# Level tables written by transfers instead of expanded by GpSimd, tiles innermost, in an attention and expert kernel

### Which function is being tuned?

```python
# x: (8, 1024, 128); H = 8 heads, LV = 12 levels; level of (t, s): 0 if t == s, l if t - s in [2^(l-1), 2^l)
h = layernorm(x)
q, k, v = h @ Wq.T, h @ Wk.T, h @ Wv.T            # per head, 128 wide
g   = -softplus(h @ Wg.T + bg)                     # decay, one per head and token
lam = softplus(h @ Wdl.T + Lparam)                 # 12 level weights per head and token
G   = cumsum(g, axis=time)
A   = (q @ k.T / sqrt(128)) * exp(G[t] - G[s]) * lam[t, level(t - s)]     # for s <= t, else 0
y   = (A @ v) @ Wo.T + h
x   = x + layernorm(y) * ln_g + ln_b
x   = x + sum over the two best experts of gate * (layernorm(x) @ We.T + be)
```

### What was edited?

The tables `ra` and `rb` are no longer expanded. They are set to zero once, and transfers write the nonzero places of each head straight into them, one transfer for each q: 8 for `ra` and 16 for `rb`, where four transfers brought `ea` and `eb`. So that what one descriptor writes is a run of eight tiles (16 bytes), the tile is the innermost index in the scratch tensors, in the tables, in the products' operands and in PSUM, where the exponentials now read one tile with a stride. Rows of the masks are put in the new order of partitions. The tables of head n+3 are asked for when the level products of head n+1 are done. The first head's come partly over ScalarE's queue. The token applies of later batches go from GpSimd to ScalarE, and the other places in the lists shift.

```diff
-        ea = [sb(f"ea{k}", [P, P], F16) for k in range(2)]
-        eb = [sb(f"eb{k}", [KB, NC * NTB], F16) for k in range(2)]
-        ra = [sb(f"ra{k}", [P, NC, NTA, TA], F16) for k in range(2)]
-        rb = [sb(f"rb{k}", [KB, NC, NTB, TB], F16) for k in range(2)]
+        ra = [sb(f"ra{k}", [P, NTA, TA, NC], F16) for k in range(2)]
+        rb = [sb(f"rb{k}", [KB, NTB, TB, NC], F16) for k in range(2)]
...
+        def load_ra(eng, n, qs):
+            b, h = divmod(n, H)
+            for q in qs:
+                eng.dma_start(ra[n % 2][q * 2 * LOW:(q + 1) * 2 * LOW, :, q, :],
+                              ea_dram[b, h * LOW:(h + 1) * LOW, :, q * T // TA:(q + 1) * T // TA]
+                              .rearrange("l r (t i) -> (l r) t i", i=NC)).then_inc(ra_in[n % 2], 16)
+
+        def load_rb(eng, n, qs):
+            b, h = divmod(n, H)
+            for q in qs:
+                eng.dma_start(rb[n % 2][q * 2 * HIGH:(q + 1) * 2 * HIGH, :, q, :],
+                              eb_dram[b, h * HIGH:(h + 1) * HIGH, :, q * T // TB:(q + 1) * T // TB]
+                              .rearrange("l r (t i) -> (l r) t i", i=NC)).then_inc(rb_in[n % 2], 16)
...
-                def load_e(n):
+                def load_levels(n):
                     if n >= 2:
-                        sp.wait_ge(rb_ready, n - 1)
+                        sp.wait_ge(l_mm, NU * (n - 1))
                     sp.wait_ge(t["stored"], EL * (n // H + 1))
-                    for part in range(2):
-                        load_e_part(sp, n, part)
+                    load_ra(sp, n, range(TA))
+                    load_rb(sp, n, range(TB))
...
-                for n in range(2):
-                    load_e_part(sp, n, 1)
+                sp.wait_ge(zeroed, 4)
+                load_ra(sp, 0, range(TA))
+                load_rb(sp, 0, range(HALF_B, TB))
+                load_ra(sp, 1, range(TA))
...
-                    if n + 4 < NH:
-                        load_e(n + 4)
+                    if n + 3 < NH:
+                        load_levels(n + 3)
...
-                def expand_a(n):
-                    k = n % 2
-                    pool.wait_ge(e_in[k], E_IN * (n // 2 + 1))
-                    if n >= 2:
-                        pool.wait_ge(l_mm, NU * (n - 1))
-                    pool.tensor_tensor(ra[k][:, :, :, :].rearrange("p i n q -> p (i n) q"),
-                                       ea[k][:, :, None].broadcast_to([P, P, TA]),
-                                       c("dma")[:, None, :].broadcast_to([P, P, TA]), ALU.mult).then_inc(ra_ready, 1)
...
+                for k in range(2):
+                    pool.memset(ra[k][:, :, :, :], 0.0).then_inc(zeroed, 1)
+                    pool.memset(rb[k][:, :, :, :], 0.0).then_inc(zeroed, 1)
...
                     for d, i0, cnt in UNITS[u]:
+                        l_tiles = l_ps[:, :, slot * HF:(slot + cnt) * HF].rearrange("p f (c i) -> p f c i", i=cnt)
+                        slot += cnt
                         for i in range(i0, i0 + cnt):
...
                                 last = act.activation(
                                     w[k][:, W_AT[j] + dd, :].rearrange("p (f c) -> p f c", f=2),
-                                    l_ps[:, :, slot * HF:(slot + 1) * HF], ACT.Exp,
+                                    l_tiles[:, :, :, i - i0], ACT.Exp,
                                     bias=bias[b % 2][:, h, BIAS_AT[dd] + j:BIAS_AT[dd] + j + 1])
...
                     if u == 0:
-                        pe.wait_ge(ra_ready, n + 1)
+                        pe.wait_ge(ra_in[k], RA_IN * (n // 2 + 1))
                     if u == 1:
-                        pe.wait_ge(rb_ready, n + 1)
+                        pe.wait_ge(rb_in[k], RB_IN * (n // 2 + 1))
...
                         if d <= 1:
                             for tb in range(NTA):
                                 f, at = divmod(tb * TA, HF)
-                                last = mm(f, l_bank[f][:, :, at:at + TA], m(f"ma{d}")[:, tb * P:(tb + 1) * P],
-                                          ra[k][:, i0:i0 + cnt, tb, :])
+                                last = mm(f, l_bank[f][:, at:at + TA, :], m(f"ma{d}")[:, tb * P:(tb + 1) * P],
+                                          ra[k][:, tb, :, i0:i0 + cnt])
```

More of the change, by code:

```diff
@@ L69 @@
 for _name, _n in (("ma0", NTA * P), ("ma1", NTA * P), ("mb1", NTB * P), ("mb2", NTB * P), ("mb4", NTB * P),
-                  ("m9", P), ("m10", P), ("ident", P), ("tri", P), ("suf", P), ("dma", TA), ("dmb", TB),
-                  ("first", E), ("neg", P)):
+                  ("m9", P), ("m10", P), ("ident", P), ("tri", P), ("suf", P), ("first", E), ("neg", P)):
     CONST[_name] = (_at, _at + _n)
@@ L91, in put @@
         out[:a.shape[0], lo:hi] = a
-    l_a, q_a = (row // TA % LOW)[:, None, None], (row % TA)[:, None, None]
+    l_a, q_a = (row // 2 % LOW)[:, None, None], (row // (2 * LOW))[:, None, None]
     t_a = np.arange(NTA)[None, :, None] * TA + q_a
@@ L99, in constants @@
     rb = np.arange(KB)
-    l_b, q_b = (rb // TB % HIGH + LOW)[:, None, None], (rb % TB)[:, None, None]
+    l_b, q_b = (rb // 2 % HIGH + LOW)[:, None, None], (rb // (2 * HIGH))[:, None, None]
     t_b = np.arange(NTB)[None, :, None] * TB + q_b
@@ L109, in constants @@
     put("suf", row[:, None] > row[None, :])
-    put("dma", (row % TA)[:, None] == np.arange(TA)[None, :])
-    put("dmb", (rb % TB)[:, None] == np.arange(TB)[None, :])
     out[:, CONST["first"][0]:CONST["first"][1]] = E - np.arange(E)
@@ L119, in program @@
     n_dram = nc.dram_tensor("n_scratch", [H // 2, P, 2, 2, P], F32, kind="Internal").ap()
-    ea_dram = nc.dram_tensor("ea_scratch", [B, 2, H * LOW, T], F16, kind="Internal").ap()
-    eb_dram = nc.dram_tensor("eb_scratch", [B, 2, H * HIGH, T], F16, kind="Internal").ap()
+    ea_dram = nc.dram_tensor("ea_scratch", [B, H * LOW, 2, T], F16, kind="Internal").ap()
+    eb_dram = nc.dram_tensor("eb_scratch", [B, H * HIGH, 2, T], F16, kind="Internal").ap()
     with ExitStack() as outer:
@@ L129, in program @@
         negm = sb("negm", [P, P], BF16)
-        identb = sb("identb", [P, P], BF16)
+        identb = sb("identb", [P, P, NC], BF16)
         identr = sb("identr", [P, P], F32R)
@@ L165 @@
 NE_ROWS = NLV * H
+HALF_B = TB // 2
 NGATE = 18
@@ L169 @@
 U_AT = {0: 0, 3: 1, 5: 2, 7: 3, 10: 4}
[L170 to L178, removed]
[4 rows of a table removed]
[L183 to L189, removed]
[4 rows of a table removed]
@@ L194 @@
[L194 to L201, removed]
+Q_AT = {5: 0, 20: 1}
@@ new lines @@
+V_AT = {11: 0, 27: 1, 40: 2, 46: 3}
+Q_OUT = {12: 0, 22: 1}
+V_HIGH = {9: 0, 27: 1, 39: 2, 45: 3}
+V_LOW = {17: 0, 33: 1, 41: 2, 51: 3}
+PE_MORE = {13: [('Y', 0)], 21: [('Y', 1)], 94: [('T', 0)], 110: [('Z', 0)], 122: [('T', 1)], 125: [('X', 0)],
[4 rows of a table added]
+DVE_MORE = {5: [('t_stat', 0), ('t_stat', 1)], 16: [('t_stat', 2)], 17: [('o', 1), ('stat1', 0)],
+            25: [('t_stat', 3)], 29: [('stat1', 2), ('stat1', 3)], 32: [('stat1', 1)], 36: [('mean1', 0)],
+            37: [('t_mean', 0)], 77: [('stat2', 1)], 89: [('stat2', 0)], 92: [('stat2', 3)], 93: [('stat2', 2)],
+            100: [('mean2', 0)], 105: [('t_low', 0)], 121: [('z', 0), ('t_low', 1)], 132: [('x_low', 0)],
+            141: [('z', 1), ('x_low', 1)], 145: [('gate', 0)], 148: [('gate', 1)], 169: [('gate', 2), ('gate', 3)],
+            173: [('softplus', 0), ('softplus', 1)], 177: [('guard', 0)], 181: [('sums', 0)], 189: [('decay', 0)],
+            196: [('log', 0)], 197: [('up', 0), ('log', 1)], 205: [('l_low', 0)], 224: [('l_low', 1)],
[3 rows of a table added]
@@ L202 @@
+ACT_MORE = {12: [('y', 0)], 26: [('y', 1)], 52: [('t_apply', 2)], 62: [('t_apply', 1)], 72: [('t_apply', 0)],
+            89: [('t_apply', 3)], 100: [('t_high', 0)], 121: [('t_high', 1), ('x_high', 0)], 129: [('x_high', 1)],
+            141: [('abs', 0)], 145: [('exp', 0), ('num', 0)], 165: [('ln', 0)], 186: [('lnl', 0)],
+            196: [('l_high', 0)], 210: [('l_high', 1)]}
+POOL_MORE = {29: [('xb', 0)], 32: [('dev1', 0)], 36: [('xb', 1), ('apply1', 1)], 37: [('t_dev', 0)],
[3 rows of a table added]
 TOKEN_PIECES = ("T", "Z", "G", "EL")
@@ L341, in main_stage @@
         s_cat, s_rows, s_fwg, s_wes, s_wetc = (sem(n) for n in ("s_cat", "s_rows", "s_fwg", "s_wes", "s_wetc"))
-        e_in, m_in = ([sem(f"{n}{k}") for k in range(2)] for n in ("e_in", "m_in"))
-        ra_ready, rb_ready, l_mm, w_done = sem("ra_ready"), sem("rb_ready"), sem("l_mm"), sem("w_done")
+        ra_in, rb_in, m_in = ([sem(f"{n}{k}") for k in range(2)] for n in ("ra_in", "rb_in", "m_in"))
+        l_mm, w_done, zeroed = sem("l_mm"), sem("w_done"), sem("zeroed")
         s_mm, a_done, a_hi_done, a_lo_done = sem("s_mm"), sem("a_done"), sem("a_hi_done"), sem("a_lo_done")
@@ L352, in main_stage @@
         out_done = [sem(f"out_done{f}") for f in range(2)]
-        E_IN, EL = 4 * 16, 4 * 16
+        RA_IN, RB_IN, EL = TA * 16, TB * 16, 4 * 16
         lng = rows[:, NLOG:NLOG + P]
```

(42 more changed lines are left out.)

### What did one profiled run look like?

The page is one execution under the profiler, slowest core; times in us unless marked ns, Lnnn a source line. Parts: engine busy times, 40 slices in busy tenths (PEclk is TensorE's granted clock), DMA queues, the critical chain, the costliest instruction groups (busy, mean ns, idle before and its releaser), DMA issues.

```text
span 1606.1 us, 29807 instructions
## 1 busy us (share of the span) xinstructions
PE 1456.4 (91%) x10678; PEld 1210.6 (75%) x10678; DVE 1030.0 (64%) x2466; ACT 1141.3 (71%) x3299; POOL 1143.1 (71%) x1067
## 2 busy tenths in 40 slices
PE   5799997899989999899989999899998999989975
PEld 5588886778867887777877788678786887878853
DVE  5457565676657766586655866467674676647665
ACT  2689886786768767686766967678676886867631
POOL 1486779766896678956798667975679666896570
PEclk8799999999999999999999999999999999999987
DMA  5200100010100101001010010001010000100000
GB/s 176 64 18 16 39 28 15 10 37 20 36 15 7 38 22 36 13 15 42 10 35 13 25 36 20 23 16 35 23 36 12 10 26 19 36 16 28 8 8 13
DMA packets 80332, 44.01 MB, mean 27 GB/s; under 512 B 21832, under 2 KB 78522, under 8 KB 80058
## 3 DMA queue, kind: packets, MB, share of 16 engines
q1 hardware_dynamic: 79484, 41.83, 9.2%
q10 hardware_dynamic: 702, 0.29, 0.1%
HBM read 32.39 MB, written 9.18 MB: 26 GB/s over the span
## 4 chain that ended last, share of the span: by engine, by line
PE 55%; POOL 18%; DVE 12%; ACT 9%; issue 4%; DMA 1%; ACTq 0%; SPq 0%; POOLq 0%; DVEq 0%
PE o_ps L1320 15%; PE l_ps L1251 7%; PE s_ps L1235 6%; POOL a_lo L596 6%; PE s_ps L1237 6%; PE s_ps L1236 6%; PE aux L1235 4%; ACT w_all L714 4%; PE aux L1236 4%; PE aux L1237 4%; DVE a_all L912 2%; ACT a_hi L737 2%; POOL ra L581 2%; POOL e_rs L602 1%; POOL yx L441 1%
## 5 line engine op out<-in xcount | busy, mean ns | idle before, releaser
L596 POOL TENSOR_TENSOR a_lo<-a_all,a_hi 128x512 fp32r<-128x512 f32 (+2 forms) x640 | 709.1, 1125 | 323.9 <-ACT a_hi L737 322.7
L912 DVE TENSOR_TENSOR a_all<-s_ps,w_all 128x512 f32<-128x512 f32 (+3 forms) x768 | 422.6, 554 | 488.4 <-PE s_ps L1237 476.3
L714 ACT ACTIVATE w_all<-l_ps,bias 128x128 f32<-128x128 f32 x2304 | 628.5, 386 | 58.1 <-PE l_ps L1251 57.5
L737 ACT ACTIVATE a_hi<-a_all 128x512 fp32r<-128x512 f32 (+2 forms) x640 | 364.0, 591 | 254.8 <-DVE a_all L912 251.5
L1320 PE MATMUL o_ps<-a_hi,v_all 128*128 128x512 f32 (+2 forms) x1280 | 472.1, 373 | 56.9 <-POOL a_lo L596 56.8
L1320 PEld LDWEIGHTS o_ps<-a_hi,v_all 128*128 128x128 f32 x1280 | 243.9, 191 | 110.5 <-POOL a_lo L596 72.5
L1235 PE MATMUL s_ps<-q_hi,xt_hi 128*128 128x512 f32 (+3 forms) x768 | 290.4, 378 | 2.5 <-DVE a_all L912 2.5
L1236 PE MATMUL s_ps<-q_lo,xt_hi 128*128 128x512 f32 (+3 forms) x768 | 268.3, 349 | 0.0
L1237 PE MATMUL s_ps<-q_hi,xt_lo 128*128 128x512 f32 (+3 forms) x768 | 268.0, 349 | 0.0
L1320 PE MATMUL o_ps<-a_lo,v_all 128*128 128x512 f32 (+2 forms) x640 | 232.4, 363 | 0.0
L1237 PEld LDWEIGHTS s_ps<-q_hi,xt_lo 128*128 128x128 f32 x768 | 147.0, 191 | 17.1
(11 more groups left out here) (175 smaller groups left out, 2216.1 us busy)
## 6 DMA issues: line engine op xcount, KB each, us to landing
mt<-m_scratch SPq DMA_DIRECT2D x62, 128.0 KB, 2.0
nt<-n_scratch SPq DMA_DIRECT2D x62, 128.0 KB, 2.6
tx<-in_L_attn_x SPq DMA_DIRECT2D x9, 512.0 KB, 4.1
out<-yn SPq DMA_DIRECT2D x16, 256.0 KB, 2.3
yx<-in_L_attn_x SPq DMA_DIRECT2D x7, 512.0 KB, 4.2
ea<-ea_scratch SPq DMA_DIRECT2D x126, 16.0 KB, 1.9
eb<-eb_scratch SPq DMA_DIRECT2D x126, 6.0 KB, 1.8
ea_scratch<-tx SPq DMA_DIRECT2D x15, 128.0 KB
```

The costliest lines, as they stand in the source:

```text
L596: pool.tensor_tensor(a_lo[r][:, 0:t1 - t0], a[r][:, 0:t1 - t0], a_hi[r][:, 0:t1 - t0].bitcast(F32), ALU.subtract).then_inc(a_lo_done, 1)
L714: last = act.activation(w[k][:, W_AT[j] + dd, :].rearrange("p (f c) -> p f c", f=2), l_ps[:, :, slot * HF:(slot + 1) * HF], ACT.Exp, bias= ...
L737: act.activation(a_hi[r][:, 0:t1 - t0], a[r][:, 0:t1 - t0], ACT.Copy).then_inc(a_hi_done, 1)
L912: dve.tensor_tensor(a[(n * NG + g) % NA][:, 0:t1 - t0], s_ps[:, g % 2, 0:t1 - t0], w[n % 2][:, at:at + (t1 - t0) // P, :].rearrange("p i n ...
```

### What were the times without the change?

| what | value |
|---|---|
| median of three runs | 1608.45 us |
| the profiled execution, its own time | 1608.22 us |
| its span on the core | 1606.1 us |
| granted TensorE clock, mean of the span | 0.968 |
| TensorE busy | 1456.4 us, 91% |
| weight loads of TensorE | 1210.6 us, 75% |
| VectorE busy | 1030.0 us, 64% |
| ScalarE busy | 1141.3 us, 71% |
| GpSimd busy | 1143.1 us, 71% |
| DMA | 80332 packets, 44.01 MB; q1's packets took 9.2% of 16 engines |
| chain that ended last | TensorE 55%, GpSimd 18%, VectorE 12%, ScalarE 9%, issue 4%, DMA 1% |
| TensorE busy in 60 to 300, 300 to 700, 700 to 1100 and 1100 to 1500 us | 224.09, 370.44, 372.84, 377.28: 1344.6 us of 1440 |

### What happened to the run time?

The kernel now needs 3.1% less time.

The kernel after takes 1558.06 us (median of four runs, 1555.48 to 1560.17), beside 1608.34 us for the kernel before on the same chip: 50.3 us less, ratio 0.9687 with a 95% interval of 0.967 to 0.9704. The profiled execution is one of 1560.17 us, its span 1558.4 us.

What follows compares the result with a forecast made beforehand. TensorE was busiest at 91%, but idle 95.4 us, mostly waiting for GpSimd's low parts, with GpSimd carrying the chain at a batch's start. The sum was 1608 − 45 + about 5 = 1568 us, range 1545 to 1598 us.

Steps and rivals of the forecast that it cites:

- the give-back of the transfers: In the prediction's sum: about 5 us added back against the 45 us gain.
- Low parts no longer queue behind the expansions, about 45 us of the 56.8 us wait: In the heads: value products wait 56.8 us for GpSimd's low parts; without expansions ahead of them, about 45 us goes.
- the move of the token applies to ScalarE: In later batches: the applies leave GpSimd for ScalarE; the prediction named this and gave it no size.
- The other waits, 38.6 us, stay, and TensorE's own work keeps its count: TensorE, 60 to 1500 us: 38.6 us of its 95.4 us idle time stays; its instruction and column counts stay.
- 24 transfers a head, about 12 us of the queue, land in time: SyncE's queue: 24 transfers instead of 4, about 12 us of a roughly 24 us head, released over a head early.
- the tables come late in every head: Strongest slower case: late tables or weight loads cost about 1 us at each first level product, about 1630 us; slower 0.09.
- The strided exponentials might cost ScalarE 46 us: ScalarE: 2304 exponentials of 386 ns; if strided PSUM reads added 20 ns each, 46 us, a few reaching TensorE.
- A few us lost at the start: At the start: eight serial issues replace two loads and an expansion of 1.9 us, losing a few us.

### Why was the prediction right, and where its sum was not?

The forecast was 1568 us, within 1545 to 1598, and faster; the kernel took 1558.06 us, against 1608.34 us. The direction and the mechanism, GpSimd's freed time, were right. That the number came within 10 us is partly luck: the expansions were priced 11 us too high (45 against 33.9) and the give-back of the transfers 4 us too low (about 5 against 8 to 10), while 28.2 us for the new places were left out, and the misses partly cancel.

**The main cause is the expansions taken off GpSimd, with the new places of other work as the second.** In the second head of each batch GpSimd was the limit: busy for 29.81 of 29.95 us in the fifth batch. The change takes the expansions and the token applies out of it. With the expansions left out and nothing in their place the kernel took 1575.9 us against 1609.8 us, 33.9 us less; with two idle multiplications a head of the same size put back into the kernel after, it took 1591.8 us, 33.8 us more. With all new places of other work and the expansions kept, it took 1581.5 us, 28.2 us less; of these, 14.2 us came with the token applies that left GpSimd, and for the other 14 us it is not shown that they are GpSimd's time. The transfers and their layout gave back 8.2 us in one pair of kernels and 10.3 us in the other. Together: 33.9 + 28.2 − 9.2 = 52.9 us, against 50.3 us measured.

**"Low parts no longer queue behind the expansions, about 45 us of the 56.8 us wait": the mechanism was right, the size was too high for the expansions.** The wait of the value products for the low parts fell by 41.1 us, to 15.7 us. But only part of that belongs to the expansions: without them alone it fell to 41.4 us and the kernel gained 33.9 us. The wait that is named at TensorE is the sum of what all of GpSimd's work causes, so it does not price one part of that work.

**The step that failed was to give the new places no term.** The prediction named the move of the token applies to ScalarE, sized nothing for it, and left the other places out. The applies alone were worth 14.2 us (1594.7 against 1608.9 us), all new places 28.2 us. The trace of the kernel before had enough to see it: at the start of the fifth batch the chain that ended last ran almost only through GpSimd from 817 to 848 us, so any work taken out of that stretch, the 56 applies of 0.44 us (24.8 us) with the rest, had a price. The moved work returned 14.2 us of 24.8 us, or 57%; leaving out 124 expansions of 1.92 us returned 33.9 us of 238 us, or 14%, because most of them stand in heads where GpSimd has slack: the two in the crowded head alone returned 29.6 − 26.5 = 3.1 us in each of seven batches, about 22 of the 33.9 us.

**"The other waits, 38.6 us, stay, and TensorE's own work keeps its count": the count held, the time did not.** Two things moved against each other. The products that make the level weights took 14.0 us more (227.2 against 213.2 us), because of their new layout: the runs of 7, 5 and 3 tiles that begin at an odd tile slowed down, those of 8, 6 and 4 did not. The prediction had no term for this; it is a part of the 8 to 10 us that the transfers and their layout gave back. All other matmuls took 21.8 us less, so that TensorE was busy for 7.8 us less in sum. Of that a part is the clock, and a small one. In the second head of the fifth batch the granted clock was 0.94 on the mean before (the upper level of 2.4 GHz with a stretch of the lower, 1.2 GHz, while TensorE was idle for 6.2 of 29.95 us), and 1.00 after (idle for 2.0 of 24.04 us); the 167 matmuls took 23.72 and 22.00 us. But two heads later it was 1.00 before and 0.93 after, and over the whole span it is 0.968 before and 0.970 after: the lower stretch has mostly moved.

**"24 transfers a head, about 12 us of the queue, land in time": held.** They took 9.3 us of the queue in a head, here at 600 us (start, us, queue, line, transfers):

```profile
600.30 3.74 SPq L404 DMA_DIRECT2D ra<-ea_scratch  x8
604.08 5.58 SPq L411 DMA_DIRECT2D rb<-eb_scratch  x16
```

In the heads no level product of the kernel after waits for a transfer; the only such wait, 2.5 us, is the first head's. SyncE's queue itself waited 499.1 us for level products before it could ask for the next tables: that is its slack.

```profile
SPq L404 <- PE l_ps L1231: 499.1, 62, 12.3
```

The forecast that the tables come late in every head, with 1630 us, did not come about. The Trainium skill's page "DMA: Bandwidth & Descriptors", under "Rules for kernel authors", advises to coalesce small transfers, since under 64 KB one mostly pays overhead. The trace agrees that each pays, 0.35 to 0.5 us of the queue for 0.8 or 4 KB, yet in the heads no product waited for that time.

**"The strided exponentials might cost ScalarE 46 us": they cost nothing** that the rows show, 387 ns against 386 ns.

**"A few us lost at the start": right in size, and for another reason than the one given.** The first level product came only 1.0 us later (45.70 against 44.69 us). What cost was the queue: the first value weights stood behind 24 transfers issued one by one, so that the first value product began at 53.79 us where it had begun at 49.47 us. With eight of the 24 moved behind them, it began at 49.66 us, and the stretch up to the second head's level products was 3.8 us shorter; the median was 1554.9 us, 3.2 us less, with intervals that overlap. Between kernels with and without the transfers the first batch holds 4.3 of 6.9 us in one pair and 6.1 of 12.3 us in the other. The slower level products are a part of the rest; how large a part stays open.

### What carries over to other kernels?

Look for the stretch in which a side engine has no idle time at all, and price a removal by how much of the removed work lies in it: here an engine at 71% over the span was at 99.5% in one head of eight, and a microsecond of work taken out was worth 0.57 us where all of it lay in that head and 0.14 us where it was spread over all heads. When a change replaces computing by many small transfers, count the queue's issue time wherever something else waits in the same queue; at the start, where nothing is prefetched, put the transfer that is needed first ahead of them. A change that also reorders work needs a term for the reordering. And a layout that is turned for the writer has a reader: look at the products' groups by shape, before and after, since the median of the products with `ra` is 193 ns in both kernels and hid that part of 14.0 us.

### What was not expected of the hardware?

- Small writes were cheap for the DMA engines. The first queue's share of the 16 engines rose from 9.2% of 1606.1 us to 14.3% of 1558.4 us, that is from 2364 to 3566 us of engine time, with 255468 − 79484 = 175984 packets more: about 7 ns for each additional packet, most of them of 16 bytes. I had only feared that they would come late.
- fp16 products whose moving operand has runs of an odd number of elements, from an odd element on, were slower: with 7 tiles (56 columns) 1024 of them keep TensorE busy for 40.6 us, as long as with 8 tiles (64 columns, 41.0 us), where the layout with the tile outermost took 37.3 us. All four kernels with the new layout show it, and none of the four with the old; the products over an even number of tiles are not slower in the same kernels, beside the same transfers. Whether the odd start or the odd length does it, or the place in PSUM, no run separates.
- The products over 8 tiles, whose moving operand and PSUM destination became contiguous, were no quicker: 194 against 195 ns. The median of the exponentials, which read PSUM with a stride, is 382 ns before and 381 ns after.
- A subtraction of 128x512 values takes GpSimd about 1.29 us (`a_lo`) and VectorE 0.69 us (`q_lo`), so GpSimd takes 1.9 times as long. The Trainium skill's page "GPSIMD Engine Reference", under "Elementwise — side-by-side cycle accounting", has GpSimd at about half of VectorE's speed for such an operation, and the trace agrees.
